# Slot numbers by one-hot matmuls and gathered rows in a two-layer kernel with routed feed-forwards

### Which function is being tuned?

```python
def _L0_ffn_ref(hidden_states, w_router, W1, b1, W2, b2):
    k = int(S * 0.5)
    scores = jnp.einsum('bsd,d->bs', hidden_states, w_router)
    top_scores, top_idx = jax.lax.top_k(scores, k)
    weights = jax.nn.sigmoid(top_scores)
    selected = jnp.take_along_axis(hidden_states, top_idx[:, :, None], axis=1)
    h = jax.nn.gelu(jnp.einsum('bkd,df->bkf', selected, W1) + b1)
    processed = jnp.einsum('bkf,fd->bkd', h, W2) + b2
    return hidden_states.at[top_idx].add(weights[:, :, None] * processed)   # per batch

def _L1_ffn_ref(x, w_r, b_r, W1, b1, W2, b2):
    k = int(0.5 * s)
    weights = (jnp.einsum('bsd,do->bso', x, w_r) + b_r).squeeze(-1)
    threshold = jax.lax.top_k(weights, k)[0][:, -1]
    selected = weights > threshold[:, None]
    blk = jnp.einsum('bsh,hd->bsd', gelu_exact(jnp.einsum('bsd,dh->bsh', x, W1) + b1), W2) + b2
    return jnp.where(selected[..., None], blk, x)

x = _layernorm(x + _L0_attn_ref(...))      # softmax attention, 16 heads, causal, position slopes
x = _layernorm(x + _L0_ffn_ref(...))
x = _layernorm(x + _L1_attn_ref(...))      # time-mixed recurrence over tokens
x = _layernorm(x + _L1_ffn_ref(...))
```

### Which lines change?

The rank stays in f32, and a new function `slot_tokens` turns "token to slot" into "slot to token". For each token it builds one-hot vectors of the slot's place in its tile (128 wide) and of the slot's tile (8 wide, multiplied by the token's place, its tile and 1), and 16 accumulating matmuls give each slot's token number. The row pass stores every normalized tile, with the score in column 1024, to a DRAM buffer X1. GpSimd gathers the 8 slot tiles from X1 by token number into five buffers, and gathers them again for the residual. The sigmoid is computed for the slots instead of for all tokens. The buffer XS, its fill with blank rows, and the token-number column are gone. The first three steps of the up-projection are done for the first 512 slots after four tiles are transposed, with the other four transposes between, and then for the last 512.

```diff
 def rows_tensor(e, k, n):
...
+    e.wait_ge(s.rk_done, n + 1)
+    for t in range(NT):
+        if t % 4 == 0:
+            e.wait_ge(s.hot_a, 4 * n + t // 4 + 1)
+        mm = e.matmul(k.P[6][:, 256:256 + 3 * NS], m.HOTA[:, t, :], m.HOTV[:, t], start=(t == 0), stop=(t == NT - 1))
+    mm.then_inc(s.hot_mm, 1)
...
+def slot_tokens(e, k, n):
+    s, m, g = k.s, k.ROUTE, k.G
+    tab = k.RTAB
+    e.wait_ge(s.rk_done, n + 1)
+    hv = Tally(s.hot_v, 4 * n)
+    v = hv.inc(e.tensor_tensor(m.GE, m.RK.unsqueeze(2).to_broadcast([128, NT, NS + 1]),
+                               tab[:, 272:281].unsqueeze(1).to_broadcast([128, NT, NS + 1]), ALU.is_ge))
+    e.wait_ge(s.hot_v, v)
+    v = hv.inc(e.tensor_reduce(m.HI, m.GE[:, :, 1:NS + 1], axis=AX.X, op=ALU.add))
+    b = hv.inc(e.tensor_tensor(m.HOTB, m.GE[:, :, 0:NS], m.GE[:, :, 1:NS + 1], ALU.subtract))
+    e.wait_ge(s.hot_v, v)
+    v = hv.inc(e.scalar_tensor_tensor(m.LO, m.HI, -128.0, m.RK, ALU.mult, ALU.add))
+    e.wait_ge(s.hot_v, b)
+    e.tensor_tensor(m.HOTV, m.HOTB.unsqueeze(2).to_broadcast([128, NT, 3, NS]),
+                    tab[:, 281:329].rearrange("p (t j) -> p t j", j=3).unsqueeze(3).to_broadcast([128, NT, 3, NS]),
+                    ALU.mult)
+    e.wait_ge(s.hot_v, v)
+    for b in range(4):
+        q = slice(4 * b, 4 * b + 4)
+        e.tensor_tensor(m.HOTA[:, q], m.LO[:, q].unsqueeze(2).to_broadcast([128, 4, 128]),
+                        tab[:, 144:272].unsqueeze(1).to_broadcast([128, 4, 128]), ALU.is_equal).then_inc(s.hot_a, 1)
+    e.wait_ge(s.hot_mm, n + 1)
+    ids = k.P[6][:, 256:256 + 3 * NS].rearrange("p (j i) -> p j i", j=3)
+    e.tensor_scalar(g.OCC, ids[:, 2], -2.0 * T, 2.0 * T, ALU.mult, ALU.add).then_inc(s.slot_id, 1)
+    e.tensor_copy(g.NUM, ids[:, 0]).then_inc(s.slot_id, 1)
+    e.wait_ge(s.slot_id, 4 * n + 2)
+    e.scalar_tensor_tensor(g.ID, ids[:, 1], 128.0, g.NUM, ALU.mult, ALU.add).then_inc(s.slot_id, 1)
+    e.wait_ge(s.slot_id, 4 * n + 3)
+    e.tensor_tensor(g.BACK, g.ID, g.OCC, ALU.add).then_inc(s.slot_id, 1)
...
 def rows_sync(e, k, n):
     for t in range(NT):
+        e.wait_ge(s.score, NT * n + t + 1)
+        e.wait_ge(s.x1_done, NT * n + t + 1)
+        e.dma_start(out=first[t], in_=k.ROWS[:, t, :]).then_inc(s.x1a_out if t % 2 == 0 else s.x1b_out, 16)
         e.wait_ge(s.x2_done, NT * n + t + 1)
         e.dma_start(out=out[t], in_=m.TWICE[t % 2]).then_inc(s.x2a_out if t % 2 == 0 else s.x2b_out, 16)
...
 def slots_gpsimd(e, k, n):
-    for t in range(NT):
-        e.indirect_dma_start(out=k.XS[n], out_offset=bass.IndirectOffsetOnAxis(ap=m.RK[:, t:t + 1], axis=0),
-                             in_=k.ROWS[:, t, :], in_offset=None, bounds_check=NSEL - 1,
-                             oob_is_err=False).then_inc(s.scat, 16)
+    def gather(j):
+        buf, sem, count = xs_load(k, n, j)
+        e.indirect_dma_start(out=buf, out_offset=None, in_=k.X1[n],
+                             in_offset=bass.IndirectOffsetOnAxis(ap=g.ID[:, j % NS:j % NS + 1], axis=0)
+                             ).then_inc(sem, 16)
...
+    e.wait_ge(s.slot_id, 4 * n + 3)
+    e.wait_ge(s.x1a_out, 16 * 8 * (n + 1))
+    e.wait_ge(s.x1b_out, 16 * 8 * (n + 1))
+    for j in range(NS):
+        if j >= NX:
+            e.wait_ge(s.xs_cast, NS * n + j - NX + 1)
+        gather(j)
     e.wait_ge(s.x2_done, NT * (n + 1))
-    e.wait_ge(s.scat, 16 * NT * (n + 1))
     load_w2(0)
     load_w2(1)
+    e.wait_ge(s.xs_cast, NS * (n + 1))
+    if n == 0:
+        e.wait_ge(s.xs_sc, NS)
+    for j in range(NS, NS + NX):
+        gather(j)
...
 def slots_sync(e, k, n):
-    for j in range(2 * NS):
-        buf, sem, count = xs_load(k, n, j)
-        if j >= NS + 3:
-            e.wait_ge(s.sl_p, NS * n + j - NS - 2)
-        elif j >= 3:
-            e.wait_ge(s.xs_cast, NS * n + j - 2)
-        e.dma_start(out=buf, in_=rows[j % NS]).then_inc(sem, 16)
...
 def slots_tensor(e, k, n):
+    for i in range(4):
+        turn(i)
+    e.wait_ge(s.tp_ev, w + 4)
...
+    for f in range(3):
+        up(f, 0)
+        if f < 2:
+            turn(4 + f)
+    turn(6)
+    turn(7)
     e.wait_ge(s.tp_ev, w + NS)
+    for f in range(3):
+        up(f, 1).then_inc(s.up_mm, 1)
+    for f in range(3, FC):
...
 def mix_sync(e, k):
-    e.dma_start(out=k.ROWS[:, :, D:ROW], in_=k.xrd.rearrange("(t p) d -> p t d", p=128)[:, :, D:ROW]
-                ).then_inc(s.id2_in, 16)
```

More of the change, by code:

```diff
@@ L29 @@
 ROW = D + 8
+NX = 5
+TABLES = 329
 def _slopes16():
@@ L37 @@
 SEMAPHORES = (
-    "cp_in const_set id_in rt_in bo_in blank_in "
+    "cp_in const_set id_in rt_in bo_in "
     "xb0_in xb1_in xb2_in xb3_in tri_in bsp_in ev_in "
@@ L47 @@
     "rw_mm z_add z_sq st st_v act_ln r_exp score st_w a_exp x1_done x2_done "
-    "x2a_out x2b_out row_mm row_ev cmp_done col_mm g_sum rank rk_done gate_e gate_d gate_r th_mm "
-    "idb_set scat xs0_in xs1_in xs2_in xs_cast tp_mm tp_ev w1_0_in w1_1_in w1_2_in w1_3_in up_mm gelu "
+    "x2a_out x2b_out row_mm row_ev cmp_done col_mm g_sum rank rk_done th_mm x1a_out x1b_out "
+    "hot_v hot_a hot_mm slot_id "
+    "idb_set xs0_in xs1_in xs2_in xs3_in xs4_in xs_cast xs_sc gate_e gate_d gate tp_mm tp_ev w1_0_in w1_1_in w1_2_in w1_3_in up_mm gelu "
     "w2_0_in w2_1_in w2_2_in w2_3_in w2_4_in w2_5_in w2_6_in w2_7_in b2_in dn_mm "
     "sl_b sl_p sl_z sl_sq sl_st sl_v sl_ln sl_r sl_c sl_out back0 back1 "
-    "id2_in kvr0_in kvr1_in kvr2_in kvr3_in kvr4_in kvr5_in kvr6_in kvr7_in dec_a mix_set "
+    "kvr0_in kvr1_in kvr2_in kvr3_in kvr4_in kvr5_in kvr6_in kvr7_in dec_a mix_set "
     "tt_mm mx_done lerp pr_mm ek er ekv chain den rcp_a rcp rwk "
@@ L115, in allocate @@
         self.otd = self.dram_in("OTh", [128, NC * 1024])
-        self.xrd = self.dram_in("xrows", [T, ROW])
+        self.xrd = self.dram_in("xrows", [T, D])
         self.bod = self.dram_in("bo_row", [1, D])
@@ L119, in allocate @@
         self.b2d = [self.dram_in(f"b2_row{n}", [1, D]) for n in range(2)]
-        self.blankd = self.dram_in("blank", [1, ROW])
         self.idfd = self.dram_in("eye", [128, 128])
-        self.rtd_ = self.dram_in("rank_tables", [128, 144])
-        self.XS = [nc.dram_tensor(f"XS{n}", [NSEL, ROW], F32, kind="Internal").ap() for n in range(2)]
+        self.rtd_ = self.dram_in("rank_tables", [128, TABLES])
+        self.X1 = [nc.dram_tensor(f"X1{n}", [T, ROW], F32, kind="Internal").ap() for n in range(2)]
         self.X2 = nc.dram_tensor("X2", [T, D], F32, kind="Internal").ap()
@@ L158, in allocate @@
             m.ST = [sb(f"slst{i}", [128, 12], F32, a)[:] for i in range(2)]
-            m.IDX = sb("IDX", [128, NS], mybir.dt.int32, a)[:]
         with ExitStack() as a:
@@ L204, in allocate @@
             m.T1 = sb("stT1", [128, NT], F32, a)[:]
-            m.SC = sb("stSC", [128, NT], F32, a)[:]
+            m.SC = self.ROWS[:, :, D]
             m.U = sb("stU", [128, NT], F32, a)[:]
@@ L216, in allocate @@
             m.TH = sb("stTH", [128, 1], F32, a)[:]
-            self.RTAB = sb("RTAB", [128, 144], F32, a)
-            m.RK = sb("RK", [128, NT], mybir.dt.int32, a)[:]
+            self.RTAB = sb("RTAB", [128, TABLES], F32, a)
+            m.RK = sb("RK", [128, NT], F32, a)[:]
+            m.LO = sb("LO", [128, NT], F32, a)[:]
+            m.HI = sb("HI", [128, NT], F32, a)[:]
+            m.GE = sb("HOTGE", [128, NT * (NS + 1)], F32, a)[:].rearrange("p (t i) -> p t i", i=NS + 1)
+            m.HOTB = sb("HOTB", [128, NT * NS], F32, a)[:].rearrange("p (t i) -> p t i", i=NS)
+            m.HOTV = sb("HOTV", [128, NT * 3 * NS], BF16, a)[:].rearrange("p (t j i) -> p t j i", j=3, i=NS)
+            m.HOTA = sb("HOTA", [128, NT * 128], BF16, a)[:].rearrange("p (t q) -> p t q", q=128)
         with ExitStack() as a:
@@ L223, in allocate @@
             m.XST = sb("XST", [128, NC * NSEL], BF16, a)[:]
-            m.XS = [sb(f"XSB{i}", [128, ROW], F32, a)[:] for i in range(3)]
+            m.XS = [sb(f"XSB{i}", [128, ROW], F32, a)[:] for i in range(NX)]
             m.XS16 = [sb(f"XSH{i}", [128, D], BF16, a)[:] for i in range(2)]
@@ L227, in allocate @@
             self.IDB = sb("IDB", [128, 128], BF16, a)
+            m.ID = sb("ID", [128, NS], mybir.dt.int32, a)[:]
+            m.BACK = sb("BACK", [128, NS], mybir.dt.int32, a)[:]
+            m.NUM = sb("NUM", [128, NS], F32, a)[:]
+            m.OCC = sb("OCC", [128, NS], F32, a)[:]
+            m.SSC = sb("SSC", [128, NS], F32, a)[:]
+            m.GATE = sb("GATE", [128, NS], F32, a)[:]
         with ExitStack() as a:
@@ L537, in attn_sync @@
     e.wait_ge(s.ctx_mm, STEPS)
-    e.dma_start(out=k.XS[1], in_=k.blankd.to_broadcast([NSEL, ROW])).then_inc(s.blank_in, 16)
-    e.dma_start(out=k.ROWS[:, 0:6, :], in_=rows[:, 0:6, :]).then_inc(s.xr0_in, 16)
+    e.dma_start(out=k.ROWS[:, 0:6, 0:D], in_=rows[:, 0:6, :]).then_inc(s.xr0_in, 16)
     e.wait_ge(s.ctx_mm, 4 * STEPS)
-    e.dma_start(out=k.ROWS[:, 8:12, :], in_=rows[:, 8:12, :]).then_inc(s.xr1_in, 16)
```

(131 more changed lines are left out.)

### What does the profiler show before the change?

One profiled execution on the slowest core, in us unless ns is written; L12 is line 12 of the kernel. 1 busy time (PEld: TensorE's weight loads), 2 busy tenths in 40 slices (PEclk: granted clock), 3 DMA queues, 4 the chain that ended last, 5 costly groups with the idle time before them and its releaser, 6 DMA issues.

```text
span 1693.1 us, 19277 instructions; the slowest of 8 cores (1667.4 to 1693.1 us)
## 1 busy us (share of the span) xinstructions
PE 1245.5 (74%) x5905; PEld 520.4 (31%) x5905; DVE 683.6 (40%) x1512; ACT 773.4 (46%) x1201; POOL 175.9 (10%) x182
## 2 busy tenths in 40 slices
PE   4999888788876731999994484747574740799996
PEld 1433222222222310444442232323231320344443
DVE  1443333543434871101231477776764790200221
ACT  4367888778885850232221324252432760133122
POOL 1000300220001012000013010101121003010000
PEclk9999989999998975899997596969686985799998
DMA  9205300400073237592213930000036326593210
GB/s 156 39 13 83 119 1 13 113 14 1 1 125 89 100 117 202 118 152 52 60 51 82 241 63 1 1 1 0 1 50 104 122 100 173 142 155 67 72 54 37
DMA packets 42658, 130.55 MB, mean 77 GB/s; under 512 B 8002, under 2 KB 14786, under 8 KB 37952
## 3 DMA queue, kind: packets, MB, share of 16 engines
q0 software_dynamic: 24096, 71.38, 23.4%
q1 hardware_dynamic: 18464, 57.96, 11.0%
HBM read 150.22 MB, written 46.30 MB: 116 GB/s over the span
## 4 chain that ended last, share of the span: by engine, by line
PE 53%; DVE 13%; issue 13%; ACT 9%; DMA 8%; POOL 1%; ACTq 0%; DVEq 0%; SPq 0%; POOLq 0%
PE SL L849 10%; PE SL L836 9%; PE CX L356 7%; PE P L316 6%; PE SL L338 5%; PE CX L836 4%; DMA XSB<-XS 3%; PE P L322 3%; PE CX L849 3%; DVE EE L1111 2%; PE SL L581 2%; DVE AB L1108 2%; DVE AB L1106 2%; DVE XK L1089 2%; DMA WV<-Wvh 2%
## 5 line engine op out<-in xcount | busy, mean ns | idle before, releaser
L415 ACT ACTIVATE PBt<-SL 128x1024 bf16<-128x1024 f32 x200 | 169.3, 890 | 42.4 <-PE SL L338 40.2
L316 PE MATMUL P<-XB,WQK 128*128 128x512 bf16 x512 | 158.6, 400 | 19.8 <-DMA XB<-xT 19.8
L412 ACT ACTIVATE PBt<-SL,BSP 128x512 bf16<-128x512 f32 (+1 forms) x240 | 130.7, 625 | 86.6 <-PE SL L338 86.2
L849 PE MATMUL SL<-W2A,Hs 128*128 128x512 bf16 x768 | 166.7, 379 | 2.9 <-ACT Hs L929 2.9
L836 PE MATMUL SL<-XST,W1A 128*128 128x512 bf16 x704 | 158.4, 384 | 2.3 <-DVE XST L863 2.3
L338 PE MATMUL SL<-QK 64*128 64x512 bf16 (+3 forms) x640 | 116.9, 361 | 48.3 <-ACT PBt L415 30.0
L1015 PE MATMUL SL<-XK,KVR 128*128 128x512 bf16 x512 | 126.5, 402 | 12.3 <-ACT EE L1054 11.4
L1002 PE MATMUL CX<-IDF,ROWS 128*128 128x128 f32 x128 | 31.2, 398 | 131.2 <-DVE XK L1089 97.5
L849 PEld LDWEIGHTS SL<-W2A,Hs 128*128 128x128 bf16 x768 | 75.0, 98 | 94.1 <-issue 3.9
L887 DVE CAST IDX<-XSB 128x1 int32<-128x1 f32 x16 | 2.4, 153 | 243.2 <-PE SL L836 225.4
L836 PEld LDWEIGHTS SL<-XST,W1A 128*128 128x128 bf16 x704 | 69.4, 99 | 87.6 <-issue 6.6
(11 more groups left out here) (157 smaller groups left out, 1928.5 us busy)
## 6 DMA issues: line engine op xcount, KB each, us to landing
XSB<-XS SPq DMA_DIRECT2D x32, 516.0 KB, 5.3
W1A<-W1g POOLq DMA_DIRECT2D x16, 1024.0 KB, 12.2
W2A<-W2g POOLq DMA_DIRECT2D x16, 1024.0 KB, 17.2
X<-TWICE SPq DMA_DIRECT2D x16, 512.0 KB, 2.8
ROWS<-X SPq DMA_DIRECT2D x16, 512.0 KB, 28.6
y<-TWICE SPq DMA_DIRECT2D x16, 512.0 KB, 2.6
XS<-blank SPq DMA_DIRECT2D x1, 4128.0 KB, 35.5
ROWS<-xrows SPq DMA_DIRECT2D x2, 2064.0 KB, 16.3
```

The costliest lines, as they stand in the source:

```text
L316: mm = e.matmul(out, k.WQK[:, w0:w0 + 128], k.XB[c][:, tt * 512:tt * 512 + 512], start=(c == 0), stop=(c == NC - 1))
L412: ac = e.activation(pb[:, i * 512 + lo:(i + 1) * 512], sl[:, i * 512 + lo:(i + 1) * 512], AF.Exp, scale=0.125, bias=k.BSP[:, b:b + 1])
L415: ac = e.activation(pb.rearrange("p (a b) -> p a b", a=2)[:, :, lo:512], sl.rearrange("p (a b) -> p a b", a=2)[:, :, lo:512], AF.Exp, scal ...
L849: mm = e.matmul(k.PAIR[i % 3][:, half * 512:half * 512 + 512], m.H[:, f * NSEL + i * 128:f * NSEL + i * 128 + 128], k.W2A[:, f * D + half ...
```

### How long did it take before?

| what | value |
|---|---|
| time, median of 3 runs | 1691.69 us |
| profiled execution, own time | 1694.65 us |
| its span (slowest core, core 0) | 1693.1 us |
| spans of the 8 cores | 1667.4 to 1693.1 us |
| busy share: PE, DVE, ACT, POOL | 74%, 40%, 46%, 10% |
| chain of waits, share by engine | PE 53%, DVE 13%, issue 13%, ACT 9%, DMA 8% |
| DMA, moved in all | 130.55 MB, mean 77 GB/s |

### What was expected?

It took TensorE's wait between rank and up-projection as the bound: 58 us becomes effectively 28 to 30, so 28 us less per layer, 56 in both, less a little for colder matmuls: 1638 us, between 1616 and 1662.

### Did it help?

New time over old: 0.964, so faster.

The changed kernel takes 1631.29 us where the one before takes 1692.65 us (medians of runs on the same chip). One of the four executions of each kernel was a slow one, with the cores of one die at a lower granted clock (1831.06 and 1735.85 us); the ratio, 0.964 with a 95% interval of 0.9624 to 0.9655, is that of the others. Forecast were 1638 us and faster by over 2%. The profiled execution took 1632.85 us; its slowest core, core 3, has a span of 1631.1 us.

The account below looks back on a forecast made before the run.

Parts of the forecast that it names:

- The whole stretch is on the path: From last rank to first up-projection matmul TensorE waits on routing alone: 58.2 us in layer 0, 57.7 us in layer 1.
- The scatter pass goes: After the rank, 23.3 us before the first slot-tile read give way to about 5 us of one-hots plus some 2 us.
- W2 behind the gathers: Slot-tile reads: 4.2 MB took about 32 us together with 2.1 MB of W2; with W2 later, about 21 us remain.
- Read by bytes 21 us, 2 us to land, 3 us for the last cast and transpose: Gathering the 8 slot tiles before the up-projection; with token numbers and first gather, 33 us in each layer.
- Some 5 us of up-projection are hidden by the early half: 24 early half-step matmuls are done by the stretch's end, at the full rate of 8.50 us for 32.
- A little off for colder matmuls: The 56 us gained in both layers shrink a little because matmuls run colder; no separate size given.
- The stores to X1 cost nothing: In the row pass, 32 added stores of 2.8 us run beside several us of work per tile; nothing counted.
- stand in series and cost 90 us: Rival: X1 stores serialize with the row pass on SyncE's queue, 90 us against 54 gained, 1728 us; slower had chance 0.04.
- The 32 us that were scaled: Time of the slot-tile reads before the change, 4.2 MB together with 2.1 MB of W2; basis of the 21 us by bytes.
- 58 less 33 and 5 more: Per layer, a 58 us stretch becomes 33 us with some 5 us of up-projection done: effectively 28 to 30 us.

### Why was the prediction right, and which term was mis-sized?

The prediction gave 1638 us, 56 us less from the two layers' stretches between the last rank and the up-projection, with a little taken off. The kernel took 1631.29 us, 61.4 us less. The mechanism was the forecast one: the stretches in which TensorE waits for the chosen rows became shorter, and little of it was paid back elsewhere.

The main cause is that the chosen rows no longer go out to DRAM by 16 scatters, only to be read back once all of these have landed. With the scatter and read replaced by token numbers and gathers, together with the row stores that the gathers need (three buffers and the old order of the up-projection on both sides, the W2 loads behind the rows on both sides), the kernel went from 1672.34 to 1643.61 us. This is the largest of four steps, though less than half of the whole: in stage, the mean over cores from rank to last up-projection matmul, it is 13.7 us in layer 0 and 13.5 us in layer 1, 27.2 of 61.6 us. The other three: W2 loads taken out from beside the reads, 11.3 and 9.7 us (shown by that edit on the kernel before, 1672.34 us); five buffers instead of three, 3.4 and 3.6 us; the early half of the up-projection's first three steps, 2.9 and 3.5 us. Together 31.3 and 30.3 us.

Point by point:

- *The whole stretch is on the path in both layers.* Right. The two stages fell by 61.6 us in the mean over the cores and the slowest core's time by 61.4 us. The cores' spans fell by 57.6 us in the mean; the 4 us between lie in other stages, 1.6 of them in layer 1's attention.
- *The scatter pass goes, and some 7 us of one-hots and a first gather take its place.* Right. The token numbers came 5.1 us after the rank against 5 forecast, the first gather at 6.1 us, and the first slot transpose starts 12.0 and 12.5 us after the rank's start instead of 28.9 and 29.1 us, 17 us earlier. But with three buffers 3 us of the 17 were lost again: three later gathers waited some 2 us each for a cast, and from the first issue to the last cast the gathers took 21.7 us where plain reads with three buffers took 18.4 us. The prediction had no term for buffers; two more of them gave this back.
- *W2 behind the gathers takes a third of the bytes, 11 us, from the read.* Right: 11.3 and 9.7 us. In the changed kernel their place is worth as much: put between gathers in the same queue, the two loads cost 11.6 and 11.5 us, and the kernel took 1656.36 us.
- *Read by bytes 21 us, 2 us to land, 3 us for the last cast and transpose: 33 us from rank to first matmul with the 7 us ahead.* This is the mis-sized term. Without the early half the first up-projection matmul starts 28.1 and 27.4 us after the rank's start (mean over cores), some 5 us sooner. The gathers took 18.6 and 17.8 us (mean over cores) from first issue to last cast where 23 were forecast. The 32 us that were scaled ran from the first read's issue to the last cast, so they held a landing already, which was then added again. They were also core 0's, the longest: the mean over cores was 30.1 and 27.4 us.
- *Some 5 us of up-projection are hidden by the early half.* Too much: 2.9 and 3.5 us (the kernel took 1638.52 us without it). The first early matmuls run at a granted clock of 0.50, the lower level, and the transposes of the last four tiles stand between and behind them. So TensorE ends this stretch, not the transfers: in layer 0 of core 3 the last gather had landed at 661.5, and its tile was cast only at 665.89, behind a wait of 3.40 us for TensorE.
- *A little off for colder matmuls.* Not seen in the full steps. They began partly at the low clock before the change too (8.50 us for the first 32 matmuls, 7.07 us for 32 later ones), and in the mean over cores and layers the first 48 took 12.4 us both before and without the early half. The low clock fell on the early matmuls instead: 3.57 us for the first 8, 1.89 us for 8 at the end of the early half.
- *The stores to X1 cost nothing, or stand in series and cost 90 us.* The first held. The row passes took 105.1 and 122.9 us against 104.1 and 123.6 us. Each store is issued while ScalarE makes the tile's second result. This is read from the trace; no run took the stores away alone.

The prediction's own sum, 58 less 33 and 5 more, gives 30 us a layer, of which it counted 28; 31.3 and 30.3 us came. That they are so near is in part luck, since three errors in size nearly met: the read was 5 us too long; 2 us too much were hidden; and the stretch before the first matmul, taken from core 0, was 58 us where the mean over cores was 56.6 and 54.0 us.

Left open: layer 1's attention is 1.1 to 1.6 us longer (328.8 to 328.9 us, mean over cores) in every kernel with gathers than in the two with scatters (327.3 and 327.7 us). What of the change does this was not tried, nor why gathers with three buffers take longer than plain reads with three.

### What carries over to other kernels?

Where an index list sends rows out to DRAM only to read them back in order, turn the list around on the chip (5 us here for 2048 tokens) and gather; the engine that waited gets most of the scatter pass back. Before any other change, look at what else is in the transfer queues while TensorE waits: moving two loads behind the reads, one line, was worth some 20 of the 61 us. Work begun early on half of the data is worth less than its own length (some 3 us of 5 here) where it runs at the low clock and shares its engine with what the other half needs.

### What did the runs show of the hardware?

- With two buffers more, gathering scattered rows was as fast as reading them in order. Eight tiles took 18.6 and 17.8 us by gathers with five buffers and 18.4 and 17.8 us by plain reads of the packed buffer with three (layers 0 and 1, mean over cores, first issue to last cast). With three buffers the gathers took 21.7 and 21.4 us; plain reads with five were not tried.
- Transfers on GpSimd's queue landed in their order of issue. With 2 MB of W2 between gathers, no slot tile came in for 13 us; on core 7 the second load landed at 658.4 and the fourth tile, issued 0.9 us behind that load, at 659.9.
- From two queues, before the change, rows and W2 shared the engines by packets and not by bytes. On all cores and in both layers the third and fourth tile landed 0.1 to 0.4 us behind the first and the second W2 load. While both ran (layer 0 of core 0, 660 to 672 us), GpSimd's queue (q0, W2) and SyncE's (q1, rows) moved about as many packets, and the rows, with the smaller ones, got a third of the bytes (packets, MB, share of the engines' time):

```profile
q0 software_dynamic: 207, 1.55, 79.2%
q1 hardware_dynamic: 214, 0.81, 22.3%
```

  The Trainium skill, in DMA: Bandwidth & Descriptors, section Queues, rings and completion order, says that a DMA engine takes turns between the queue rows that it has work for, a packet at a time; the equal counts agree with it, though they do not show how much is moved in one turn.
- On core 3 of the changed kernel the first gather of 516 KB in layer 0, with none before it, landed 4.5 us after its issue, and the median of the layer's first 13 is 8.6 us, with others under way. The Trainium skill, in DMA: Bandwidth & Descriptors, section Anatomy of one DMA, gives a fit for transfers issued by GpSimd of 2.0 us and the bytes at 436 GB/s, an estimate of 3.2 us for 528,384 bytes; the measured landing is longer, with all eight cores at work.
